# A convolution-attention hybrid block on one core: head sums first in GpSimd's units, last-unit sums on VectorE, TensorE's program as a loop

## The chip, the core and the metric

One core of one Trainium2 chip runs the whole program. The core has TensorE (PE, matmuls; PEld is its weight load), VectorE (DVE), ScalarE (ACT), GpSimd (POOL) and SyncE (SP, which here only issues DMAs). The metric is the device time of one execution in microseconds. All data stays in 32 bit; products that need it are made from a high and a low part of each operand (three matmuls for one).

## What is computed

The input is 16 images of 256 channels and 32 x 32 places, so 1024 tokens of 256 values in each of 16 batches. The reference, cut:

```python
x = conv_attention(x) * gamma + x          # 1x1 convolutions, softmax over channels
t = to_tokens(x)                           # [16, 1024, 256]
t = t + attn(_ln_t(t)); t = t + ffn(_ln_t(t))

def attn(x):                               # 8 heads of 32, two softmaxes each
    q1, k1 = heads(x @ Q1_w.T), heads(x @ K1_w.T + K1_b)
    q2, k2 = heads(x @ Q2_w.T), heads(x @ K2_w.T + K2_b)
    v = heads(x @ V_w.T)
    a1 = softmax(q1 @ k1.T / scale); a2 = softmax(q2 @ k2.T / scale)   # scale = 32 ** 0.5
    o = ((a1 - lam * a2) @ v)              # then heads side by side, 256 channels
    xn = group_norm(o.T, groups=4) * gn_w + gn_b     # mean and variance over 64 channels x 1024 tokens
    return xn.T @ out_w.T + out_b

def ffn(x):                                # router, top 2 of 8 experts, and a shared expert
    combine = zeros(n, 8).at[rows, topk_idx].set(topk_scores)
    y = (silu(x @ W_gate[e]) * (x @ W_up[e])) @ W_down[e]
    return shared(x) + sum(combine[:, e] * y[e])
```

## The kernel before

Each engine has a program of its own, written by hand, and the engines meet at semaphores that count up. VectorE, ScalarE, GpSimd and SP loop over the batches; TensorE's program is written out for all 16 batches (`attention(b)`, then `behind_attention(b)`), so its waits compare with constants.

**The start of a batch.** TensorE makes the projections q1, k1, q2, k2 through a ring of two PSUM slots that VectorE and ScalarE empty ("proj"). k2 is made in two halves behind "proj 2", and VectorE subtracts its high part for each half (`k2_low_part`, L921). Then the first scores of the maximum pass ("score", TensorE L1232) go through the same ring, two slots of 128 x 1024; VectorE reduces each to a row maximum (L803). Between them stand the value products (`values`, L1276), which ScalarE copies out. A "turn" (L1238) transposes the eight columns of maxima; VectorE (L812, L813) and SP's DMAs (`load_aux`) bring them into the stack as rows.

**Units.** A batch has 16 units, one per head and softmax. A unit works on eight key tiles of 128 keys, in four pairs. TensorE forms the transposed scores (L1307) from the stack, with the row maxima subtracted; ScalarE takes the exponential (L548) into one of four buffers (`probs`); TensorE forms the product with the values (`weighted`, L1253). Twelve scores of the maximum pass run ahead for the next unit, so TensorE's L1232 and VectorE's L803 go on in every pair. SP loads the stack of the next unit with five DMAs (`load_stack`, L301), in a queue with all its other transfers.

**Sums.** The softmax's denominators come from sums of the exponentials in two groups, tiles 0 to 3 and 4 to 7. GpSimd adds five times a unit (L401), each 128 x 1024; VectorE makes the first sum of the second group (`pair_sum`, L896); TensorE multiplies the totals by ones (`add_up`, L1260). VectorE takes the reciprocals (L824), scales the products (`head_out`), and GpSimd adds the two softmaxes of a head (`add_head`, L379, in odd units from 3 on, behind the first group's sums). SP writes the finished head to the channel layout (`save_head`, L315). In the last unit, 15, all four sums are GpSimd's, and tiles 6 and 7 go to the ones product directly.

**Behind the attention.** The group norm's two halves (L852 to L879 on VectorE, TensorE's L1202) stand around unit 15's end; ScalarE (L559) and VectorE (L965, L887) write the normalised heads as high and low parts, TensorE adds the residual (L1363) and projects (`project_out`, L1355), and after the token norm the feed-forward layers run, mixed with the next batch's convolutions.

Of the kernel before, what the change touches and what calls it, by code (L numbers as in the profile page):

```python
# [7 lines left out]
F32 = mybir.dt.float32  # L8
# [31 lines left out]
def alone(u):  # L40
# [5 lines left out]
ADDED = [u * NT + kt for u in range(UNITS) for group in sum_groups(u) for kt in group[1:]  # L46
         if u == UNITS - 1 or kt != sum_groups(u)[1][1]]
# [22 lines left out]
def adds(tile):  # L70

    u, kt = divmod(tile, NT)
    upto = max([kt] + [group[1] for group in sum_groups(u) if kt == group[0]])
    return sum(at <= u * NT + upto for at in ADDED)

# [8 lines left out]
VALUES_AT = ((-1,), (0, 1, 2), (3, 4), (5, 6))  # L84
PROJ_BESIDE = ((5, 1), (5, 2), (5, 3), (6, 0), (6, 1), (6, 2), (6, 3), (7, 0))
# [25 lines left out]
VALUES_BEHIND = {("score", 0, q): (tt,) for q, tt in ((0, 0), (1, 1), (2, 2), (3, 3), (5, 4), (6, 5), (7, 6))}  # L111
# [20 lines left out]
RECIP_AT, HEAD_AT = (4, 5), 7  # L132
RECIPS = len(RECIP_AT)
# [5 lines left out]
def build(nc, x, w_split, w_full, out):  # L139
    ctx = ExitStack()  # L140
    with ctx:
# [46 lines left out]
        hh, hl = (stack[:, slot, 0, :].rearrange("p (s n) -> p s n", s=2) for slot in range(2))  # L188
        gu = free[:, 4 * HALF:5 * HALF]
# [38 lines left out]
        proj_hi, k2_full, k2_low = sem("proj_hi"), sem("k2_filled"), sem("k2_low")  # L228
        stack_in = [sem(f"stack_in{s}") for s in range(NST)]
        aux_in = [sem(f"aux_in{s}") for s in range(NST)]  # L230
        st_full, p_ready, pv_done = sem("st_filled"), sem("probs_ready"), sem("pv_done")
        sum_pool, sum_dve, ones_done = sem("sum_by_pool"), sem("pair_sum_by_dve"), sem("ones_done")
# [3 lines left out]
        on_ready, on_hi, on_lo = sem("on_ready"), sem("on_hi"), sem("on_lo")  # L236
        y1_full, y1_act, y1_dve = sem("y1_filled"), sem("y1_by_act"), sem("y1_by_dve")
# [13 lines left out]
        def _(sp):  # L251
# [17 lines left out]
            def batch(b, following):  # L269
                def load_stack(u):  # L270
# [7 lines left out]
                    if u < 2:  # L278
# [8 lines left out]
                        if m == 0:  # L287
                            sp.wait_ge(ring_free, b * len(RING) + RING_AT["proj", 1] + 1)
                        else:
                            sp.wait_ge(k2_low, b * NH + NH)  # L290
# [12 lines left out]
                def load_aux(u):  # L303

                    sp.wait_ge(ring_free, b * len(RING) + RING_AT["turn", u] + 1)
                    for part in range(2):
# [23 lines left out]
                for t in range(CT):  # L330

                    if t == 0:
                        sp.wait_ge(on_hi, b * NH * CT + NH)
# [35 lines left out]
        def _(pool):  # L369
# [4 lines left out]
            with pool.Fori(0, B) as b:  # L374

                def add_head(h):
# [5 lines left out]
                for u in range(UNITS):  # L382
                    for g, group in enumerate(sum_groups(u)):
                        n = u * GROUPS + g
                        total = psums[:, n % NS, :]
                        for kt in group[1:]:
# [3 lines left out]
                            if k - 1 not in ADDED and kt > group[1]:  # L390

                                pool.wait_ge(sum_dve, b * (UNITS - 1) + u + 1)
# [9 lines left out]
                        if g == 0 and u % 2 and u >= 3:  # L402
                            add_head((u - 3) // 2)

        @block.scalar
        def _(act):
# [77 lines left out]
            with act.Fori(0, B) as b:  # L484
# [39 lines left out]
                for k in range(4):  # L524
# [980 lines left out]
```

## Time and profile before

| | |
|---|---|
| median of three executions | 5987.94 us (5986.15 to 5989.47) |
| profiled execution | 5990.82 us |
| span of its trace | 5989.0 us |
| TensorE busy | 5785.5 us, 97% |
| VectorE busy | 4930.1 us, 82% |
| ScalarE busy | 3243.1 us, 54% |
| GpSimd busy | 3142.9 us, 52% |
| mean granted TensorE clock | 0.989 |

The span runs from the first to the last instruction of the trace; the time of an execution has a little more around it. Busy times add up what an engine spends in data instructions; the time of a matmul is partly modelled. In a timeline row the first number is the start, the second how long that group of equal instructions lasted; a bracket at the end gives how long the engine was idle before, and what ended it. Batches differ by little: a batch takes 367.0 to 371.9 us.

### The profile page before, as it was taken

What the parts mean: (1) busy time and instruction counts of PE and PEld (TensorE: products, weight loads), DVE (VectorE), ACT (ScalarE), POOL (GpSimd) and SP (SyncE); (2) the same over time, 40 slices, a digit from 0 to 9 for tenths busy, and PEclk for the clock granted to TensorE, in tenths of its full rate; (3) what the DMA queues carried; (4) which work ended last, traced back from release to release, by engine and by line L of the source; (5) the groups of instructions that cost most, each with busy time, mean ns of one, the idle gap of its engine ahead of it and who ended that gap; (6) DMA issues with size and microseconds to landing.
All of it is one profiled execution on the core that took longest, in us unless ns stands there. A gap on an engine that the chain in (4) does not pass through costs nothing.

```text
span 5989.0 us, 117331 instructions
## 1 busy us (share of the span) xinstructions
PE 5785.5 (97%) x39472; PEld 3692.3 (62%) x39472; DVE 4930.1 (82%) x6807; ACT 3243.1 (54%) x5836; POOL 3142.9 (52%) x1382
## 2 busy tenths in 40 slices
PE   6999999999999999999999999999999999999999
PEld 4566565655656556575665756657566575665656
DVE  5978879688896888979788797887978879788797
ACT  4645546455564555646556465564645646456464
POOL 2816638175380754808448083571835718267282
PEclk8999999999999999999999999999999999999999
DMA  2212222122222222222222221222212222122221
GB/s 77 59 48 61 60 51 58 57 55 60 52 54 62 52 60 55 48 62 58 57 54 48 63 60 55 54 51 59 59 53 56 50 63 59 49 60 48 67 59 47
DMA packets 148810, 338.00 MB, mean 56 GB/s; under 512 B 38624, under 2 KB 61280, under 8 KB 139744
## 3 DMA queue, kind: packets, MB, share of 16 engines
q1 hardware_dynamic: 146656, 329.33, 22.5%
q8 instruction: 313, 5.13, 0.4%
q14 instruction: 305, 2.50, 0.1%
q10 hardware_dynamic: 1536, 1.05, 0.1%
HBM read 90.49 MB, written 17.30 MB: 18 GB/s over the span
## 4 chain that ended last, share of the span: by engine, by line
PE 77%; DVE 8%; issue 6%; DMA 2%; ACT 2%; POOL 2%; SPq 1%; DVEq 0%; POOLq 0%; ACTq 0%
PE psum L1088 18%; PE psum L1307 16%; PE psum L1232 14%; PE psum L1253 14%; PE psum L1400 7%; PE psum L1260 3%; DVE minus_max L803 3%; POOL prob_sums L401 2%; PE psum L1140 1%; PE psum L1355 1%; DMA stack<-stage 1%; DMA prob_sums<-combine_rows_dram 1%; ACT probs L548 1%; PE psum L1238 1%; DVE small L718 1%
## 5 line engine op out<-in xcount | busy, mean ns | idle before, releaser
L548 ACT ACTIVATE probs<-psum 128x512 f32<-128x512 f32 x4096 | 2218.1, 595 | 1264.9 <-PE psum L1307 1222.9
L401 POOL TENSOR_TENSOR prob_sums<-prob_sums,probs 128x1024 f32<-128x1024 f32 x992 | 2362.2, 2381 | 413.8 <-DVE prob_sums L896 306.3
L803 DVE TENSOR_REDUCE minus_max<-psum 128x1 f32<-128x1024 f32 x2048 | 2394.7, 1206 | 164.8 <-PE psum L1232 157.4
L401 POOL TENSOR_TENSOR prob_sums<-probs 128x1024 f32<-128x1024 f32 x272 | 649.6, 2388 | 2314.1 <-ACT probs L548 2313.6
L1307 PE MATMUL psum<-stack 98*128 98x512 f32 x4096 | 1449.0, 434 | 11.6 <-ACT probs L548 7.3
L1232 PE MATMUL psum<-stack 96*128 96x512 f32 x4096 | 1213.8, 407 | 31.6 <-DVE minus_max L803 18.3
L1253 PE MATMUL psum<-probs,v_tokens 128*32 128x256 f32 x16384 | 1118.2, 390 | 0.0
L1307 PEld LDWEIGHTS psum<-stack 98*128 98x128 f32 x4096 | 717.7, 190 | 557.7 <-ACT probs L548 347.1
L1232 PEld LDWEIGHTS psum<-stack 96*128 96x128 f32 x4096 | 719.9, 190 | 307.7 <-DVE minus_max L803 113.0
L1253 PEld LDWEIGHTS psum<-probs,v_tokens 128*32 128x32 f32 x16384 | 458.3, 111 | 467.3 <-issue 225.7
L1088 PE MATMUL psum<-act_hi,w_hi 128*128 128x512 f32 x1730 | 694.5, 401 | 12.6 <-DVE act_lo L782 10.9
L1088 PE MATMUL psum<-act_lo,w_hi 128*128 128x512 f32 x1730 | 683.1, 395 | 0.0
L1088 PE MATMUL psum<-act_hi,w_lo 128*128 128x512 f32 x1730 | 682.6, 395 | 0.0
L603 ACT ACTIVATE probs<-psum 128x512 f32<-128x512 f32 x288 | 172.0, 597 | 685.9 <-PE psum L1088 685.9
L824 DVE RECIPROCAL recip_sum<-psum 128x128 f32<-128x128 f32 x512 | 478.1, 939 | 24.1 <-PE psum L1260 21.1
L1049 DVE SCALAR_TENSOR_TENSOR probs<-probs,psum 128x512 f32<-128x512 f32 x288 | 197.7, 686 | 308.4 <-ACT probs L603 306.6
L1400 PE MATMUL psum<-stack,w_hi 128*128 128x512 f32 x1152 | 419.5, 407 | 8.8 <-DVE stack L1012 8.8
L1088 PEld LDWEIGHTS psum<-act_hi,w_hi 128*128 128x128 f32 x1730 | 325.1, 188 | 118.1 <-DVE act_lo L782 14.7
L1088 PEld LDWEIGHTS psum<-act_lo,w_hi 128*128 128x128 f32 x1730 | 325.8, 188 | 73.3
L1088 PEld LDWEIGHTS psum<-act_hi,w_lo 128*128 128x128 f32 x1730 | 325.6, 188 | 71.7
L896 DVE TENSOR_TENSOR prob_sums<-probs 128x1024 f32<-128x1024 f32 x240 | 329.4, 1372 | 13.6 <-ACT probs L548 13.6
L1260 PE MATMUL psum<-prob_sums,ones 128*32 128x256 f32 x4096 | 323.8, 388 | 2.0 <-POOL prob_sums L401 1.6
(157 smaller groups left out, 4846.9 us busy)
## 6 DMA issues: line engine op xcount, KB each, us to landing
stack<-stage SPq DMA_DIRECT2D x1024, 128.0 KB, 3.0
stack<-stage SPq DMA_DIRECT2D x256, 256.0 KB, 3.1
prob_sums<-combine_rows_dram SPq DMA_DIRECT2D x128, 256.0 KB, 4.0
stage<-combine_rows_dram SPq DMA_DIRECT2D x128, 256.0 KB, 3.3
x_tile<-x_dram SPq DMA_DIRECT2D x34, 512.0 KB, 3.6
x_tile<-o_head SPq DMA_DIRECT2D x480, 32.0 KB, 1.9
stack<-max_rows SPq DMA_DIRECT2D x512, 4.0 KB
y_dram<-residual SPq DMA_DIRECT2D x16, 512.0 KB, 2.8
```

The source lines that it names most:

```text
L401: nc.gpsimd.tensor_tensor(total, first, probs[:, k % NP, :], ALU.add).then_inc(sum_pool, 1)
L548: nc.scalar.activation(probs[:, k % NP, half * HALF:(half + 1) * HALF], ps[:, exp_bank(k) + half, :], ACT.Exp).then_inc(p_ready, 1)
L803: v.tensor_reduce(nm[:, u % 2, q:q + 1], flat_in, AX.X, ALU.max, negate=True).then_inc(ring_free, 1)
L824: v.reciprocal(rec[:, cols], ps[:, 6 + u % 2, CQ + cols.start:CQ + cols.stop]).then_inc(step, 1)
L896: v.tensor_tensor(psums[:, n % NS, :], probs[:, (k - 1) % NP, :], probs[:, k % NP, :], ALU.add).then_inc(sum_dve, 1)
L1049: link(v.scalar_tensor_tensor(gu, th[:, i % 2, :], 1.0, ps[:, bank, :], ALU.add, ALU.mult))
L1088: ins = mm(dst, wt[:, w + kt * wn[0]:w + kt * wn[0] + wn[1]], xx[:, kt, act_cols], start=(first and n == 0), stop=(last and n == 3 * CT - 1))
L1232: last = mm(slot[:, half, :], stack[0:AUX, s, 0, q * P:(q + 1) * P], stack[0:AUX, s, 1, half * HALF:(half + 1) * HALF], start=True, stop=True)
L1253: last = mm(ps[HD * c:HD * c + HD, bank, 0:CQ], vt[:, kt, HD * h:HD * h + HD], probs[:, k % NP, c * CQ:(c + 1) * CQ], start=(kt == 0), sto ...
L1260: ins = mm(ps[HD * c:HD * c + HD, 6 + u % 2, CQ:2 * CQ], ones[:, :], tile[:, c * CQ:(c + 1) * CQ], start=False, stop=last, skip_group_chec ...
L1307: mm(ps[:, exp_bank(k) + half, :], stack[0:KS, s, 1, kt * P:(kt + 1) * P], stack[0:KS, s, 0, half * HALF:(half + 1) * HALF], start=True, s ...
L1400: last = mm(ps[:, t, :], wt[:, col:col + P], hx[:, i % 2, :], start=(e == 0 and n == 0), stop=(e == NE - 1 and n == 2))
```

## The change

The diff has five parts.

1. **Head sums.** In units 3, 5, ... 13 GpSimd's `add_head` stands ahead of the unit's sums, no longer between its two groups. The one for head 6 comes behind unit 14's sums.
2. **Last-unit sums.** GpSimd's loop ends at unit 14. The four sums of unit 15 are VectorE's (`last_sum`), on a semaphore of their own.
3. **Batch start.** k2's second half is made behind score (0, 1). ScalarE copies it raw to the fourth `probs` buffer, GpSimd subtracts its high part. The values move by a place (`VALUES_BEHIND`), and the first weighted product goes into unit 0's first pair (`FIRST_VALUES_AT`). ScalarE issues the second of unit 0's two rows of maxima.
4. **Tail.** VectorE takes the reciprocals of unit 15's first half before it finishes the first half's norm. For channels 128 to 255, first half of the tokens, VectorE writes the high part and ScalarE the normalised value; the other half is as before. TensorE's out projection takes its products in another order. Of the four output copies ScalarE makes three, VectorE one.
5. **TensorE's program.** It is `attention(0)`, `first_heads(0)`, then a loop of three rounds with five batches each, then `second_heads(15)`. The loop's edge lies in the out projection. Waits inside compare with registers.

The diff's core:

```diff
 (GpSimd)
-                for u in range(UNITS):
+                pool.wait_ge(k2_raw, b + 1)
+                pool.wait_ge(proj_hi, b * PROJ_STEPS + 8)
+                nc.gpsimd.tensor_tensor(stage[:, 1, 3, HALF:N].bitcast(F32R), k2_part, stage[:, 0, 3, HALF:N],
+                                        ALU.subtract).then_inc(k2_rest, 1)
+                for u in range(UNITS - 1):
+                    if u % 2 and u >= 3:
+                        add_head((u - 3) // 2)
...
-                        if g == 0 and u % 2 and u >= 3:
-                            add_head((u - 3) // 2)
+                add_head(HEADS - 2)
 (ScalarE)
+                nc.scalar.activation(k2_part, ps[:, 5, :], ACT.Identity, bias=vec(V_K2B)).then_inc(k2_raw, 1)
-                for k in range(4):
+                for k in range(3):
                     copy_values(k)
+                act.wait_ge(ring_free, b * len(RING) + RING_AT["turn", 0] + 1)
+                nc.scalar.dma_start(stack[AUX + 1:AUX + 2, 0, 0, :]...).then_inc(aux_in[0], 16)
+                copy_values(3)
...
-                for half in range(NH):
-                    norm_heads(1, half, xh).then_inc(on_hi, 1)
+                norm_heads(1, 0, on_sb).then_inc(on_first, 1)
+                norm_heads(1, 1, xh).then_inc(on_hi, 1)
 (VectorE)
+                        if u == UNITS - 1:
+                            for g, at in (((0, 1),), ((0, 2),), ((1, 4),), ())[pair]:
+                                last_sum(g, at)
                 norm_variance(0)
+                sum_recips(UNITS - 1, 0)
                 norm_rest(0)
-                for part in range(RECIPS):
-                    sum_recips(UNITS - 1, part)
+                sum_recips(UNITS - 1, 1)
...
+                norm_by_dve(0, xh).then_inc(on_hi_dve, 1)
+                norm_low(0, 1)
+                dve.wait_ge(on_hi_dve, b + 1)
+                norm_low(1, 0)
+                norm_by_dve(1, on_sb).then_inc(on_ready, 1)
+                dve.wait_ge(on_ready, b + 1)
+                norm_low(1, 1)
 (TensorE)
-VALUES_BEHIND = {("score", 0, q): (tt,) for q, tt in ((0, 0), (1, 1), (2, 2), (3, 3), (5, 4), (6, 5), (7, 6))}
+VALUES_BEHIND = {("score", 0, q): (q - 1,) for q in range(2, NT)}
+VALUES_BEHIND["proj", 2] = (0,)
+FIRST_VALUES_AT = ((0,), (1, 2), (3, 4), (5, 6))
...
-            for b in range(B):
-                attention(b)
-                behind_attention(b)
+            attention(0)
+            first_heads(0)
+            with pe.Fori(0, (B - 1) // 5) as fifth:
+                for n in range(5):
+                    second_heads(fifth * 5 + n)
+                    attention(fifth * 5 + n + 1)
+                    first_heads(fifth * 5 + n + 1)
+            second_heads(B - 1)
```

The order of the instructions shows what moved. On GpSimd in an odd unit, before (L401 are the unit's sums, L379 the head sum):

```order
L401 TENSOR_TENSOR prob_sums<-prob_sums,probs 128x1024 [waits sum_by_pool]
L378 ISA
L379 TENSOR_TENSOR o_head<-o_head,route 128x256 [waits o_free]
L392 REGISTER_ALU
L393 REGISTER_ALU [waits pair_sum_by_dve]
L399 REGISTER_ALU [waits probs_ready]
L401 TENSOR_TENSOR prob_sums<-prob_sums,probs 128x1024 [waits sum_by_pool]
```

and in the changed kernel, in the same unit (L423 are the sums, L399 the head sum):

```order
L398 REGISTER_ALU
L399 TENSOR_TENSOR o_head<-o_head,route 128x256 [waits o_free]
L415 REGISTER_ALU
L418 REGISTER_ALU [waits probs_ready]
L423 TENSOR_TENSOR prob_sums<-probs 128x1024 [waits ones_done]
L415 REGISTER_ALU
L421 REGISTER_ALU [waits probs_ready]
L423 TENSOR_TENSOR prob_sums<-prob_sums,probs 128x1024 [waits sum_by_pool]
```

The head sum went from behind the third sum, where the wait for VectorE's pair sum follows it, to ahead of the first.

On TensorE at the start of a batch, behind the third projection, before (L1232 are scores, L1276 values):

```order
L1232 MATMUL psum<-stack 128x512 [waits stack_in0,ring_free]
L1232 MATMUL psum<-stack 128x512
L1276 MATMUL psum<-w_hi,act_hi 128x256
L1276 MATMUL psum<-w_lo,act_hi 128x256
L1276 MATMUL psum<-w_hi,act_lo 128x256
```

and in the changed kernel (L1285 are scores, L1141 here k2's second half, L1332 values):

```order
L1285 MATMUL psum<-stack 128x512 [waits stack_in0,ring_free]
L1285 MATMUL psum<-stack 128x512
L1285 MATMUL psum<-stack 128x512 [waits ring_free]
L1285 MATMUL psum<-stack 128x512
L1141 MATMUL psum<-act_hi,w_hi 128x512
L1141 MATMUL psum<-act_hi,w_lo 128x512
```

The second score follows the first directly, and k2's second half stands behind both.

On TensorE in the out projection of the changed kernel, at the edge of the loop (L1397 are products of the projection):

```order
L1397 MATMUL psum<-act_lo,w_hi 128x512 [waits on_lo]
L1397 MATMUL psum<-act_lo,w_hi 128x512
L1512 UNCONDITIONAL_BRANCH
L1512 ISA
L1397 MATMUL psum<-act_hi,w_hi 128x512 [waits on_hi_by_dve]
L1397 MATMUL psum<-act_hi,w_lo 128x512
```

Before, no branch stood in TensorE's program. The body of the loop holds 8955 matmuls and 2472 register operations; the loop is entered once and goes back twice.

## Rows read from the trace of the kernel before

**Rows 1.** Page, busy time, share of the span and instructions of each engine.

```profile
PE 5785.5 (97%) x39472; PEld 3692.3 (62%) x39472; DVE 4930.1 (82%) x6807; ACT 3243.1 (54%) x5836; POOL 3142.9 (52%) x1382
```

**Rows 2.** Stretches of batches: start, unit 0, units 1-14; unit 0 elsewhere, twice.

```profile
core 0: us, PE busy (x) PEld busy (x) DVE busy (x) ACT busy (x) POOL busy (x), PEclk, DMA share, GB/s
1935.26:1949.80 14.54, 12.87 (x75) 10.35 (x75) 13.55 (x15) 3.08 (x5) 0.00 (x0) 1.00 0.48 101
1949.80:1965.17 15.37, 14.52 (x99) 7.90 (x97) 12.31 (x13) 8.68 (x16) 8.89 (x4) 0.89 0.02 5
1965.17:2153.68 188.51, 187.48 (x1522) 109.05 (x1518) 173.87 (x195) 117.17 (x216) 161.75 (x72) 1.00 0.27 59
...
2319.24:2333.33 14.09, 13.05 (x98) 7.17 (x96) 12.34 (x13) 8.68 (x16) 8.75 (x4) 1.00 0.02 6
...
837.44:854.22 16.78, 15.94 (x98) 8.77 (x96) 12.16 (x13) 8.79 (x16) 8.72 (x4) 0.80 0.02 5
```

**Rows 3.** Timeline of an odd unit: VectorE, GpSimd, TensorE; last, a head sum alone.

```profile
3939.53 1.20 DVE L896 TENSOR_TENSOR prob_sums<-probs 128x1024 f32<-128x1024 f32 x1
3940.66 2.34 DVE L803 TENSOR_REDUCE minus_max<-psum 128x1 f32<-128x1024 f32 x2
...
3946.31 2.36 DVE L803 TENSOR_REDUCE minus_max<-psum 128x1 f32<-128x1024 f32 x2 [0.39 <-PE psum L1232]
...
3934.76 4.86 POOL L401 TENSOR_TENSOR prob_sums<-prob_sums,probs 128x1024 f32<-128x1024 f32 x2
3939.56 1.77 POOL L379 TENSOR_TENSOR o_head<-o_head,route 128x256 f32<-128x256 f32 x1
...
3942.81 1.09 PE L1232 MATMUL psum<-stack 96*128 96x512 f32 x4
...
2069.17 0.73 POOL L379 TENSOR_TENSOR o_head<-o_head,route 128x256 f32<-128x256 f32 x1
```

**Rows 4.** Timeline of VectorE in unit 14 of a batch: its pair sum.

```profile
2163.12 2.87 DVE L896 TENSOR_TENSOR prob_sums<-probs 128x1024 f32<-128x1024 f32 x1 [0.85 <-ACT probs L548]
```

**Rows 5.** Timelines of TensorE and SP in unit 4; last, the waits table.

```profile
2014.14 1.17 PE L1232 MATMUL psum<-stack 96*128 96x512 f32 x4 [1.03 <-DMA stack<-stage]
...
2004.72 2.45 SPq L315 DMA_DIRECT2D x_tile<-o_head  x4
2007.31 4.27 SPq L301 DMA_DIRECT2D stack<-stage  x5
...
PE psum L1232 <- DMA stack<-stage: 9.3, 17, 1.3
```

**Rows 6.** Timelines of VectorE and TensorE at a batch start; last two from units.

```profile
1937.14 0.74 DVE L921 SCALAR_TENSOR_TENSOR stage<-psum,w_full,stage 128x512 fp32r<-128x512 f32 x1
...
1945.95 0.27 PE L1238 MATMUL psum<-w_full,minus_max 128*8 128x128 f32 x1 [0.80 <-DVE minus_max L803]
...
1951.48 0.73 PE L1232 MATMUL psum<-stack 96*128 96x512 f32 x2 [0.40 <-DVE minus_max L803]
...
1953.14 0.98 PE L1307 MATMUL psum<-stack 98*128 98x512 f32 x2 [0.45 <-ACT probs L548]
...
1960.63 1.07 PE L1253 MATMUL psum<-probs,v_tokens 128*32 128x256 f32 x16
...
1967.26 0.64 PE L1253 MATMUL psum<-probs,v_tokens 128*32 128x256 f32 x8
```

**Rows 7.** Timelines of TensorE and VectorE at the tail of the same batch.

```profile
2181.43 0.64 PE L1260 MATMUL psum<-prob_sums,ones 128*32 128x256 f32 x8 [0.18 <-POOL prob_sums L401]
...
2189.43 0.74 PE L1355 MATMUL psum<-act_lo,w_hi 128*128 128x512 f32 x2 [1.06 <-DVE act_lo L887]
...
2181.75 0.16 DVE L877 RECIPROCAL small<-small 128x1 f32<-128x1 f32 x1 [2.82 <-ACT small L553]
...
2182.56 1.77 DVE L824 RECIPROCAL recip_sum<-psum 128x128 f32<-128x128 f32 x2 [0.19 <-DVE small L879]
```

**Rows 8.** Waits table, ScalarE's way back; register operations of one line of ScalarE.

```profile
ACT L495 <- issue: 30.8, 15, 2.2
...
L547 ACTq ALU_OP  x4080: 35/35/35, 101.9 to 5869.1; - x195
```

More of the change, by code:

```diff
@@ L305, in load_aux @@
                     sp.wait_ge(ring_free, b * len(RING) + RING_AT["turn", u] + 1)
-                    for part in range(2):
+                    for part in range(2 if u else 1):
                         sp.dma_start(stack[AUX + part:AUX + part + 1, u % NST, 0, :].bitcast(F32)
@@ L1283, in attention @@
                     ring_step(item)
[L1284 to L1287 removed]
+                    if item in (("proj", 2), ("score", 0, 1)):
+                        half = int(item[0] == "score")
+                        split_mm(ps[:, 4 + half, :], W_QK + 3 * CT * C, (C, P),
+                                 slice(half * HALF, (half + 1) * HALF)).then_inc(k2_full, 1)
                     for tt in VALUES_BEHIND.get(item, ()):
@@ L1317, in attention @@
                                 add_up(*late)
-                        for at in VALUES_AT[pair]:
-                            if u * NT + at >= 0:
-                                weighted(*divmod(u * NT + at, NT))
+                        for at in VALUES_AT[pair] if u else FIRST_VALUES_AT[pair]:
+                            weighted(*divmod(u * NT + at, NT))
                         if pair == 3:
@@ L1328, in attention, with project_out, first_heads, second_heads @@
                 add_up(UNITS - 1, 1)
-            def behind_attention(b):
+            def project_out(b, kt, half, low):
+                if low:
+                    pe.wait_ge(on_lo, b * NH * CT + NH * kt + half + 1)
+                elif (kt, half) == (1, 0):
+                    pe.wait_ge(on_hi_dve, b + 1)
+                else:
+                    pe.wait_ge(on_hi, b * 3 + NH * kt + half + 1 - kt)
+                cols = slice(half * HALF, (half + 1) * HALF)
+                for k in (2 * half, 2 * half + 1):
+                    w = W_O + kt * C + (k % 2) * P
+                    for n, (wt, xx) in enumerate(((wh, xl),) if low else ((wh, xh), (wl, xh))):
+                        last = mm(ps[:, k, :], wt[:, w:w + P], xx[:, kt, cols],
+                                  start=False, stop=(kt == CT - 1 and low))
+                    if kt == CT - 1 and low:
+                        last.then_inc(y1_full, 1)
+            def first_heads(b):
+                pe.wait_ge(res_in, b * CT + CT)
+                pe.wait_ge(g_var, b * CT + 1)
+                for k in range(4):
+                    mm(ps[:, k, :], ident(), res[:, k % 2, k // 2 * HALF:(k // 2 + 1) * HALF], start=True, stop=False)
+                project_out(b, 0, 0, False)
+                norm_groups(b, 1)
+                project_out(b, 0, 1, False)
+                project_out(b, 0, 0, True)
+            def second_heads(b):
                 def layer_norm():
                     tokens(b)
-                    pe.wait_ge(y1_act, b * 2 + 2)
-                    pe.wait_ge(y1_dve, b * 2 + 2)
+                    pe.wait_ge(y1_act, b * 3 + 3)
                     conv_vk(b + 1)
```

132 lines of the change are left out of this document (69 added, 63 removed).

## The prediction

> **What bounds the kernel now.** I read the busy times first: TensorE is busy 97% of the span [rows 1], so a microsecond counts only if TensorE itself gets rid of it, waits less, or gets a faster clock. Then I cut one of the 16 batches into stages [rows 2]: 14.5 us of batch start, 15.4 us of unit 0, 188.5 us of units 1 to 14. In the last TensorE is busy 187.5 of 188.5 us at full clock. Those units have no idle time to win apart from a few waits, but they can lose: VectorE is busy 173.9 us there and GpSimd 161.8 us, and both feed TensorE. The start is the other way round: VectorE is busy 13.55 of 14.54 us, TensorE 12.87.
>
> Unit 0 shows three lengths over the batches [rows 2]: 14.09 us at a granted clock of 1.00, 15.37 at 0.89 and 16.78 at 0.80. TensorE drops from 2.4 to 1.2 GHz for part of the unit. Of the 16 batches 7 look like the first, 4 like the second, 5 like the third: 4 x 1.28 + 5 x 2.69 = 18.6 us in the whole run.
>
> The sum below is made against the profiled execution, 5990.82 us (span 5989.0). The median is 5987.94, so 2.9 is taken off at the end.
>
> **Batch start and unit 0: -13.3 us.** VectorE loses one 0.74 us k2 subtraction between its reductions [rows 6]. ScalarE's raw copy and GpSimd's subtraction take its place: ScalarE is busy 3.1 of 14.5 us there, and GpSimd not at all [rows 2], so that is hidden. The 0.74 does not arrive whole, since the first score still waits for its stack DMA. Moving the reductions up one by one, and putting k2's second half where TensorE would wait for a ring slot, the transpose that now waits 0.80 for the last maximum [rows 6] comes 0.4 earlier. In unit 0 the first weighted product moves into the idle 0.40 to 0.45 us ahead of the third score tile [rows 6]; its cost, 1.07 less 0.64 [rows 6], is 0.43 for eight matmuls. Together 0.83 x 16 = 13.3. Bounds: 0 (the idle shifts to the next ring slot) and -19 (the 0.74 arrives whole: 1.17 x 16). ScalarE's DMA issue for the unit's second row is hidden in its idle time; uncovered it would cost about 0.6 us, as a DMA issue on SP takes (2.45 for four [rows 5]), 10 us in all, inside the range below.
>
> **Clock in unit 0: -14 us.** The fall comes right behind the waits of 0.40 and 0.45 us [rows 6] at the unit's start, and the edit fills them. Seven batches have the same waits and keep the clock, so they are not the whole reason. I take three quarters of the 18.6: -14; bounds 0 and -18.6.
>
> **Stack loads: -11 us.** SP sends the finished head (issued at 2004.72) ahead of the next unit's stack (2007.31, 4.27 us for five issues), and TensorE's next score waits 1.03 us for it [rows 5]. The waits table has 9.3 us in 17 such waits [rows 5]. It counts matmuls; a wait that a weight load takes is not in it, so I take a little more. With the head summed first in GpSimd's unit, SP sends the head before the units meet, and the load can move up by the 2.6 us between the two issues, more than the 1.03 that was lacking. Bounds -9.3 and, with the 1.03 in each of 16 batches, -16.5.
>
> **Head sum ahead of the third add: +30 us.** This is the price of the same edit. In an odd unit GpSimd's two adds end at 3934.76 + 4.86 = 3939.62, and VectorE's pair sum begins at 3939.53 and takes 1.20: it comes exactly when GpSimd is through [rows 3]. The head sum, now behind it, shows 1.77 there because it waits for the pair sum; alone it takes 0.73 [rows 3], with the gap to the next add an estimated 0.79. That the two exclude each other can be seen in unit 14, where the pair sum falls into GpSimd's adds and takes 2.87 instead of 1.20 [rows 4]. With the head first, the three adds end 0.79 later and the pair sum waits 0.77. Behind it on VectorE are the two reductions at 3940.66; the scores at 3942.81 need the first of their ring slots free, with some 0.3 us to spare [rows 3]. So TensorE loses about 0.47 us in each of units 3, 9, 11 and 13; in units 5 and 7, which carry projections and last longer, the adds have room. 4 x 16 x 0.47 = 30. The other end is 0: VectorE is idle 0.39 us once per unit [rows 3] and may catch up before TensorE is short. Upper bound 35, at 0.55 a unit. I take 30, since the idle 0.39 stands behind the place where the scores are wanted, not ahead of it.
>
> The Trainium skill, "SBUF — State Buffer", section "Who interferes with whom", says that a VectorE instruction with two SBUF inputs shares a read port with GpSimd and that whoever issues first has it for the whole instruction. The trace agrees in the 2.87 [rows 4]; by that rule the edit gives the port to GpSimd longer, and the +30 stays.
>
> **Last-unit sums and tail: +2 us.** GpSimd ends the last sum just too late: TensorE waits 0.18 us for it [rows 7]. VectorE needs 1.2 us where GpSimd needs 2.4, so that wait goes: -0.18 x 16 = -2.9. But VectorE now reads the last unit's first sum of denominators before it finishes the first half's norm. That reciprocal cannot start before the last ones product ends, at about 2182.07, and takes 0.89; the norm's step stood at 2181.75 [rows 7], so ScalarE's norm of the first half and its DMA issues behind it come some 1.2 us later. TensorE bridges most of it with the residual's eight matmuls, and its wait of 1.06 for the low part [rows 7] is relieved since VectorE now makes the second half's high part itself. I take +0.5 for out projection, -0.2 for output copies (split 3 to 1 now), net +0.3 with the first term's 0.18 off: +0.12 x 16 = 2. Bounds -8 and +8 (half a microsecond a batch either way).
>
> **The loop: 0 us.** ScalarE's program already is such a loop, and its way back costs 2.05 us a time (30.8 in 15) [rows 8]. On TensorE there are three such jumps, into the loop and twice back; uncovered 6.2 us. They stand in the out projection, where TensorE has to wait for the norm anyway (1.06 us before [rows 7]), and its program runs ahead of the array there, so I count 0; bounds 0 and 6.2. Register operations are new: 2472 in a body of five batches, run three times, 7416 in all. On ScalarE such an operation takes 35 ns [rows 8]. All of it exposed would be 260 us; at 0 each lies under the matmul that runs ahead of it. TensorE's program runs ahead of the array, and a wait that is already met costs nothing there; I take 0, the nearest case for an engine that is 97% busy with matmuls of 0.2 us and more.
>
> The Trainium skill, "Runtime: NRT & Kernel Launch", section "Instruction fetch mechanics", says that a taken branch out of the prefetched window forces a fetch before anything goes on, and for that reason kernels are better unrolled: it speaks against this loop. The trace agrees with a stall, 2.05 us on ScalarE [rows 8]. "Advanced Engine Details and Errata", section "Control Flow Timing", gives 108 ns for a compare and branch; by that figure three jumps would be an estimated 0.3 us. Neither changes the sum.
>
> **Sum.** -13.3 - 14 - 11 + 30 + 2 + 0 = -6.3 us: 5984.5 on the profiled execution's scale, 5982 on the median's.
>
> **Rivals.** A, VectorE's idle time absorbs the pair sum's wait: the +30 is gone, 5982 - 30 = 5952. For it: the 0.39 us of idle time in every unit [rows 3]. Against: TensorE has only 0.3 to spare. Chance 0.25.
>
> B, the other side: TensorE's register operations are exposed. If one in ten, 7416 / 10 x 35 ns = 26 us: 6008. For it: the weight loads of TensorE follow one another without a gap, and a wait's register must be computed in program order just ahead of its matmul; unit after unit runs at 99% busy [rows 2], so nothing takes it up. Against: ScalarE carries 4080 such operations at line 547 alone [rows 8], beside its exponentials, without a wait of its own for them in the table. It decides from 12 us on, that is 1.6 ns for each of the 7416. Chance 0.14.
>
> C, the clock stays down in unit 0 as before (+14) and out projection starts a further 0.5 us late in every batch (+8): 5982 + 22 = 6004. For it: nine batches fall and seven with the same waits don't, so the waits may have little to do with it. Against: nothing else idle stands before the fall. Chance 0.16.
>
> **How the numbers follow.** The forecast has 0.45. Its own range, from the clock's bounds (-5 to +14), the start's (-6 to +13) and the tail's, is 5966 to 5996, as they will hardly all fall on one side. The measurement can tell some 0.2%, 12 us, from no change: faster is below 5976, slower above 6000. The forecast gives 0.13 of its 0.45 to faster and 0.02 to slower, its own ends; A gives all of its 0.25 to faster; B 0.12 to slower; C, at 6004 just beyond the line, 0.10. Faster 0.38, slower 0.24, same 0.38. The range is 5945 to 6010: it takes in A's and B's times, and leaves out what lies beyond them, some 2 in 10.
>
> **What would show it.** (1) In the start: the transpose's wait shorter than 0.80, the stage 0.4 us shorter. (2) Unit 0 near 13.7 us at clock 1.00 in nearly all batches. (3) No wait of the score for the stack DMA. (4) Units 3, 9, 11 and 13 half a microsecond longer than units 2, 8, 10 and 12, and the pair sum in them near 2 us long. (5) The last ones product waits for nothing; the first half's low part is later. (6) No gap of TensorE put down to "issue" but at three places. If (4) fails, A holds; if all units are longer alike, B; a clock below 1.00 in unit 0, C.

## The result, and the profile after

The changed kernel takes 5974.06 us (median of 20 runs, 5968.47 to 5980.94), the kernel before 5987.43 us in as many; the ratio is 0.998, with an interval of 0.9974 to 0.9987. The change gains 13.4 us, where 6 were forecast; the time lies in the forecast's range. The profiled executions differ by as much: spans of 5975.4 and 5989.0 us. The page of the changed kernel, busy times and the chain of waits:

```profile
PE 5774.6 (97%) x39472; PEld 3682.5 (62%) x39472; DVE 5003.3 (84%) x6839; ACT 3258.7 (55%) x5868; POOL 2957.9 (50%) x1334
PE 79%; DVE 10%; issue 6%; DMA 2%; ACT 2%; SPq 0%; DVEq 0%; ACTq 0%
```

TensorE has 11 us less work time than in [rows 1] with the same number of matmuls; the mean granted clock is 0.992, where it was 0.989. GpSimd has dropped out of the chain; its share went to VectorE. The sixth batch (it starts at 1925) by stages: start, unit 0, units 1 to 13, units 14 and 15 with the end, out projection. The columns are those of [rows 2].

```profile
1925.39:1939.55 14.16, 13.05 (x73) 10.82 (x74) 13.44 (x14) 3.57 (x6) 1.29 (x1) 1.00 0.49 104
1939.55:1953.55 14.00, 13.09 (x99) 7.12 (x97) 12.26 (x13) 8.68 (x16) 8.66 (x4) 1.00 0.02 5
1953.55:2142.49 188.94, 188.20 (x1521) 109.08 (x1517) 175.63 (x194) 117.18 (x216) 157.94 (x72) 1.00 0.28 60
2142.49:2171.84 29.35, 26.79 (x239) 13.33 (x236) 24.55 (x29) 18.53 (x34) 16.66 (x8) 0.88 0.02 6
2171.84:2187.23 15.39, 11.41 (x38) 7.30 (x35) 9.51 (x25) 5.46 (x9) 0.00 (x0) 0.89 0.25 79
```

Start and unit 0 are shorter than in [rows 2], unit 0 at full clock. TensorE's transpose in that start, and the third score tile of unit 0 with the product now ahead of it, the rows that answer to [rows 6]:

```profile
1935.69 0.27 PE L1291 MATMUL psum<-w_full,minus_max 128*8 128x128 f32 x1 [0.60 <-DVE minus_max L834]
...
1942.37 0.64 PE L1306 MATMUL psum<-probs,v_tokens 128*32 128x256 f32 x8
1942.94 0.95 PE L1363 MATMUL psum<-stack 98*128 98x512 f32 x2
```

The transpose waits 0.20 us less, and the 0.45 ahead of the score tile is filled; the 0.40 ahead of the maximum pass's score [rows 6] is still there. The stretch that the prediction calls units 1 to 14 ends where unit 14 begins, so it holds units 1 to 13; it grew by 0.4 us. The out projection of 15.39 us is one of two; the other fourteen take 10.99.

The starts of the first matmul of every stage in all 16 batches of the two traces give the whole account:

| stage, all 16 batches | forecast us | measured us |
|---|---|---|
| batch start | -6.4 | -5.8 |
| unit 0 (product moved, clock) | -20.9 | -19.7 |
| units 1 to 14 (stack loads -11, head sum +30) | +19 | +19.6 |
| unit 15, out projection without jumps, token norm | +2 | -14.7 |
| jumps of the loop, register operations | 0 | +9.0 |
| the rest (feed-forward, lead-in) | 0 | -2.0 |
| sum | -6.3 | -13.6 |

In the first two rows the forecast's 13.3 is divided as its own text does, 0.40 and 0.43 a batch. The fourth row is -14.4 in unit 15, +1.8 in the out projection and -2.1 in the token norm, where -2.9, +8 and -3.2 were forecast. The batch start is counted from its first score on. Just ahead of it, where k2's second half stood, the first value products now stand, and behind them a wait for the first score's stack DMA; counted from there, the start is shorter by 0.42 us a batch and not by 0.36.

**Head sum.** In every batch of the changed kernel units 4, 10 and 12 take 14.1 us and unit 14 takes 12.6, where an undisturbed one takes 13.5 and 12.1. The end of unit 3 and the beginning of unit 4, on VectorE, GpSimd and TensorE:

```profile
1991.29 1.85 DVE L930 TENSOR_TENSOR prob_sums<-probs 128x1024 f32<-128x1024 f32 x1
1993.06 2.34 DVE L834 TENSOR_REDUCE minus_max<-psum 128x1 f32<-128x1024 f32 x2
...
1987.19 4.86 POOL L423 TENSOR_TENSOR prob_sums<-prob_sums,probs 128x1024 f32<-128x1024 f32 x2
1993.37 4.83 POOL L423 TENSOR_TENSOR prob_sums<-prob_sums,probs 128x1024 f32<-128x1024 f32 x2 [1.32 <-DVE prob_sums L930]
...
1994.59 0.63 PE L1285 MATMUL psum<-stack 96*128 96x512 f32 x2
1995.45 0.73 PE L1285 MATMUL psum<-stack 96*128 96x512 f32 x2 [0.23 <-DVE minus_max L834]
```

The pair sum lasts 1.85 us, 1.20 in [rows 3], since GpSimd's adds end at 1992.05. The reductions come late, and in the first pair of unit 4 the second score waits for a ring slot. In [rows 3] both scores ran in one piece (1.09, x4). The bracket's 0.23 is less than what the unit loses, since ends of matmuls are modelled; the length of the unit as a whole is the measure.

**The jump.** TensorE's out projection in a batch without a jump (1810) and with one (2182), then the waits table, and the loop's branch with its shortest, median and longest duration in ns:

```profile
1810.56 0.50 PE L1397 MATMUL psum<-act_hi,w_hi 128*128 128x512 f32 x1 [1.00 <-DVE act_hi L1014]
...
2182.32 0.50 PE L1397 MATMUL psum<-act_hi,w_hi 128*128 128x512 f32 x1 [3.87 <-issue]
2182.66 0.40 PE L1397 MATMUL psum<-act_hi,w_lo 128*128 128x512 f32 x1
2185.43 0.63 PE L1397 MATMUL psum<-act_hi,w_lo 128*128 128x512 f32 x1
...
PE psum L1397 <- issue: 7.9, 2, 4.0
...
L1512 PEldq COMPARE_BRANCH  x3: 82/4841/5019, 2177.3 to 5863.9; - x3
```

The jump stops TensorE for 3.87 us where it would have waited 1.00, and behind the stop matmuls last 0.63 instead of 0.40: the clock has fallen. So 10.99 became 15.39 and 15.56. The branch itself is on record with 4.84 and 5.02 us where it goes back, and with 0.08 us the last time, where it does not. The way into the loop costs nothing: batch 0 has 10.99.

The loops of the other engines show that a way back has no one price. From the branch to the engine's next instruction it takes 0.23 to 0.26 us on GpSimd and 0.25 to 0.31 on SP, whose loops have 259 and 238 instructions a round in the trace, 2.4 to 2.7 on ScalarE (940) and 2.8 to 3.0 on VectorE (888), and 4.9 and 5.1 on TensorE (27332).

**The tail.** TensorE, ScalarE, GpSimd and VectorE in unit 15 of the changed kernel, in a batch at full clock:

```profile
3270.22 0.39 PE L1255 MATMUL psum<-small,w_full 128*128 128x4 f32 x2 [2.09 <-DVE small L888]
...
3270.05 1.09 ACT L579 ACTIVATE probs<-psum 128x512 f32<-128x512 f32 x2 [1.34 <-POOL prob_sums L423]
...
3265.12 4.82 POOL L423 TENSOR_TENSOR prob_sums<-prob_sums,probs 128x1024 f32<-128x1024 f32 x2 [1.31 <-ACT probs L579]
...
3265.20 2.34 DVE L883 COPY small<-small 128x8 f32<-128x8 f32 x1
3267.64 2.32 DVE L886 SCALAR_TENSOR_TENSOR small<-small 128x8 f32<-128x8 f32 x1
```

TensorE still waits 2.09 us in unit 15. GpSimd's last two sums of unit 14 run until 3269.94, and meanwhile two tiny VectorE steps of 128 x 8 last 2.3 us each. What follows the wait is new: GpSimd has no more sums to make, and the end comes 14.06 us after unit 15's first matmul, where it took 15.8 to 16.0 us before at the same clock. The kernel before, ScalarE and TensorE at the end of such a unit (16.04 us, clock 1.00):

```profile
3284.30 1.08 ACT L548 ACTIVATE probs<-psum 128x512 f32<-128x512 f32 x2 [1.62 <-POOL prob_sums L401]
...
3285.43 0.64 PE L1260 MATMUL psum<-probs,ones 128*32 128x256 f32 x8 [1.20 <-ACT probs L548]
...
3286.67 0.64 PE L1260 MATMUL psum<-prob_sums,ones 128*32 128x256 f32 x8 [0.16 <-POOL prob_sums L401]
```

GpSimd's sums keep ScalarE from a free buffer for 1.62 us, and TensorE waits 1.20 us for ScalarE's exponential and then 0.16 for the last sum. The batch of [rows 7] has a clock of 0.89 in unit 15: there TensorE itself is late, and only the last 0.18 shows.

### The profile page after: what moved, and what is told of

Read it like the earlier page. It is cut to its first block, busy times and chain, and to the rows that moved or that the text cites. A ratio compares the mean times of both kernels' runs of the same rounds, so it can differ in the third digit from the quotient of the medians.

```text
span 5975.4 us, 124404 instructions
## 1 busy us (share of the span) xinstructions
PE 5774.6 (97%) x39472; PEld 3682.5 (62%) x39472; DVE 5003.3 (84%) x6839; ACT 3258.7 (55%) x5868; POOL 2957.9 (50%) x1334
## 4 chain that ended last, share of the span: by engine, by line
PE 79%; DVE 10%; issue 6%; DMA 2%; ACT 2%; SPq 0%; DVEq 0%; ACTq 0%
PE psum L1141 18%; PE psum L1363 16%; PE psum L1285 15%; PE psum L1306 14%; PE psum L1463 7%; DVE minus_max L834 5%; PE psum L1313 4%; PE psum L1193 1%; PE psum L1397 1%; PE psum L1332 1%; PE psum L1291 1%; DMA prob_sums<-combine_rows_dram 1%; DMA stack<-stage 1%; DVE small L749 1%; DVE small L886 1%
## 5 line engine op out<-in xcount | busy, mean ns | idle before, releaser
L423 POOL TENSOR_TENSOR prob_sums<-prob_sums,probs 128x1024 f32<-128x1024 f32 x960 | 2288.2, 2384 | 474.3 <-DVE prob_sums L930 394.8
L1285 PE MATMUL psum<-stack 96*128 96x512 f32 x4096 | 1219.6, 406 | 39.3 <-DVE minus_max L834 28.9
L393 POOL TENSOR_TENSOR stage<-probs,stage 128x512 fp32r<-128x512 f32 x16 | 20.7, 1291 | 2143.2 <-ACT probs L545 2143.2
L1285 PEld LDWEIGHTS psum<-stack 96*128 96x128 f32 x4096 | 713.9, 189 | 323.4 <-DVE minus_max L834 143.0
L423 POOL TENSOR_TENSOR prob_sums<-probs 128x1024 f32<-128x1024 f32 x240 | 574.2, 2393 | 272.6 <-ACT probs L579 272.6
L1141 PE MATMUL psum<-act_hi,w_hi 128*128 128x512 f32 x1730 | 694.3, 401 | 12.8 <-DVE act_lo L813 10.9
L1141 PE MATMUL psum<-act_lo,w_hi 128*128 128x512 f32 x1730 | 682.9, 395 | 0.0
L1141 PE MATMUL psum<-act_hi,w_lo 128*128 128x512 f32 x1730 | 682.5, 395 | 0.0
L1141 PEld LDWEIGHTS psum<-act_hi,w_hi 128*128 128x128 f32 x1730 | 325.1, 188 | 118.8 <-DVE act_lo L813 14.7
L1141 PEld LDWEIGHTS psum<-act_lo,w_hi 128*128 128x128 f32 x1730 | 325.5, 188 | 73.6
L1141 PEld LDWEIGHTS psum<-act_hi,w_lo 128*128 128x128 f32 x1730 | 325.6, 188 | 71.8
L930 DVE TENSOR_TENSOR prob_sums<-probs 128x1024 f32<-128x1024 f32 x240 | 355.8, 1482 | 14.0 <-ACT probs L579 14.0
```

The source lines that it names most:

```text
L423: nc.gpsimd.tensor_tensor(total, first, probs[:, k % NP, :], ALU.add).then_inc(sum_pool, 1)
L930: v.tensor_tensor(psums[:, n % NS, :], probs[:, (k - 1) % NP, :], probs[:, k % NP, :], ALU.add).then_inc(sum_pair, 1)
L1141: ins = mm(dst, wt[:, w + kt * wn[0]:w + kt * wn[0] + wn[1]], xx[:, kt, act_cols], start=(first and n == 0), stop=(last and n == 3 * CT - 1))
L1285: last = mm(slot[:, half, :], stack[0:AUX, s, 0, q * P:(q + 1) * P], stack[0:AUX, s, 1, half * HALF:(half + 1) * HALF], start=True, stop=True)
```

## The experiments

Numbers of units are means over 16 batches of the run's trace, from first matmul to first matmul; "unit 15" goes to the residual's first matmul. The times are medians. The kernel before, timed beside each run, took 5983.9 to 5986.8 us, so a difference between the totals of two runs is good to some 3 us; what a unit gains is read from the traces.

**Head sums back between the groups.** The changed kernel with

```diff
-                    if u % 2 and u >= 3:
-                        add_head((u - 3) // 2)
                     for g, group in enumerate(sum_groups(u)):
...
+                        if g == 0 and u % 2 and u >= 3:
+                            add_head((u - 3) // 2)
```

> The changed kernel with one part undone: the head sum stands between the two groups of sums again. Theory H (the head sum ahead of the third add makes the pair sum, and with it the scores of the next unit, late): units 4, 10 and 12 go from 14.10 us in every batch back to a mean of 13.80 with the stack-load waits of before in some batches, unit 14 from 12.65 to 12.15; 48 x 0.30 + 16 x 0.5 = 22 us less than the changed kernel, about 5952. Rival L (register operations in TensorE's loop lengthen these units): they stay at 14.10 and the time at 5974.

Measured: 5965.43 us (5958.28 to 5974.82). Unit 4 fell to 13.86, unit 10 to 13.87, unit 12 to 13.67, varying from 13.5 to 15.0 as before, and unit 14 to 12.15. The waits for the stack came back:

```profile
PE psum L1285 <- DMA stack<-stage: 17.6, 31, 1.8
```

(8.6 in 16 in the changed kernel, all at the batch starts, where k2's second half no longer covers the first score's DMA.) H holds in the units: the head sum makes the extra time, and the rival L falls, since the loop is still there. The total moved by 9 us and not by 22, because unit 15 went to 16.40, with the clock at 0.80 in eight batches instead of three, and at 1.00 in none. Why it falls more often here is open.

**TensorE's program written out.** The changed kernel with

```diff
-            with pe.Fori(0, (B - 1) // 5) as fifth:
-                for n in range(5):
-                    second_heads(fifth * 5 + n)
...
+            for n in range(B - 1):
+                second_heads(n)
+                attention(n + 1)
+                first_heads(n + 1)
```

> The changed kernel with TensorE's program written out for all batches again, everything else as changed. Theory J (only the two jumps back cost, 4.4 and 4.6 us in the out projection of batches 5 and 10): out projection 10.99 in all 16 batches, all units as in the changed kernel within 0.05 us, time 9 us less, about 5965. Rival R (register operations cost too, one in ten exposed at 35 ns): units and feed-forward stage get shorter too, 26 us more, about 5939.

Measured: 5966.87 us (5962.10 to 5971.40). The out projection takes 10.99 in all 16 batches, 9.0 us less in sum; units 1 to 14 differ by 2 us in sum out of 3225. J holds, R falls: 7416 register operations cost nothing that can be seen. Unit 0 takes 14.09 here, 14.01 with the loop.

**Five rounds of three batches.** The changed kernel with `Fori(0, (B - 1) // 3)` and `range(3)`.

> The changed kernel with TensorE's loop as five rounds of three batches, so four jumps back and not two. Theory J (each jump back costs some 4.5 us in the out projection where it stands): out projection 15.4 to 15.6 us in batches 3, 6, 9 and 12, two more than the changed kernel, 9 us more, about 5983. Rival B (the cost goes by the size of the body that is jumped over): about 2.7 us at each of the four, time as the changed kernel, 5974 to 5976.

Measured: 5983.92 us (5979.70 to 5991.16). The four batches have 15.94, 15.37, 16.79 and 15.76; the others stay at 10.98. The waits table of this run:

```profile
PE psum L1397 <- issue: 16.7, 4, 4.4
```

J again, with 5.0 us for each jump: between three and five batches the cost goes by the number of jumps, not by the size of the body.

**First weighted product alone.** The kernel before with

```diff
-                        for at in VALUES_AT[pair]:
-                            if u * NT + at >= 0:
-                                weighted(*divmod(u * NT + at, NT))
+                        for at in VALUES_AT[pair] if u else FIRST_VALUES_AT[pair]:
+                            weighted(*divmod(u * NT + at, NT))
```

> The kernel before with one part added: the first weighted product stands in unit 0's first pair. Theory F (it fills the 0.4 us waits, and these waits are what the clock falls behind): unit 0 about 14.05 us at clock 1.00 in all 16 batches, 18 to 20 us less than before, about 5968. Rival K (the new order of k2 and the values in the batch start keeps the clock up): unit 0 still has three lengths, mean 15.2 less at most 0.4; 0 to 7 us less, about 5984.

Measured: 5976.35 us (5971.69 to 5979.68), 10 less than the kernel before beside it (5986.84), and 14.7 less in the traces. Unit 0 is at full clock in all 16 batches; start and unit 0 together lose 18.6 us, just what the fallen clock had cost. Unit 15 and the feed-forward stages took 4 us back. Two batches that took 16.8 us before, and the next transpose of TensorE in the first:

```profile
836.73:850.82 14.09, 13.08 (x98) 7.06 (x96) 12.33 (x13) 8.69 (x16) 8.76 (x4) 1.00 0.02 6
1573.13:1587.23 14.10, 13.09 (x98) 7.07 (x97) 12.35 (x13) 8.68 (x16) 8.76 (x4) 1.00 0.02 6
...
844.07 0.27 PE L1239 MATMUL psum<-w_full,minus_max 128*8 128x128 f32 x1 [0.61 <-DVE minus_max L804]
```

The kernel before, the same transpose in a batch at full clock:

```profile
2326.58 0.27 PE L1238 MATMUL psum<-w_full,minus_max 128*8 128x128 f32 x1 [0.18 <-DVE minus_max L803]
```

A unit 0 at full clock takes 14.09 us with the product and without it. The 0.45 that was filled comes back as 0.43 more at this transpose, 4 us later, where VectorE's reductions decide. So the filled gap saves nothing by itself; the whole gain is the clock.

**First weighted product late.** The reverse: the changed kernel with `FIRST_VALUES_AT = ((), (0, 1, 2), (3, 4), (5, 6))`.

> The changed kernel with one part undone: the first weighted product goes back to unit 0's second pair. Theory F (this placement alone keeps the clock up in unit 0): unit 0 shows 14.1 to 16.8 us again at clocks from 1.00 to 0.80, mean some 15.2, 19 us more, about 5993. Rival K (the new order of the batch start is enough as well): unit 0 near 14.1 to 14.4 in all batches, 0 to 7 us more, 5974 to 5981.

Measured: 5988.11 us (5985.70 to 5991.47). Six of 16 batches fall again, to 15.37 and 16.79:

```profile
468.86:485.65 16.79, 15.94 (x98) 8.70 (x97) 12.20 (x13) 8.79 (x16) 8.75 (x4) 0.80 0.02 4
837.92:851.92 14.00, 13.06 (x98) 7.21 (x96) 12.26 (x13) 8.68 (x16) 8.66 (x4) 1.00 0.02 5
```

Both ways F holds: the place of eight matmuls, in the idle 0.45 us ahead of the third score tile, is what keeps the clock up in unit 0. It isn't the amount of idle time, which is 1.0 us in the unit at full clock either way. The lower mean (14.76, not 15.24) leaves open whether the new batch start helps a little: six batches against nine is too few to tell.

**Last-unit sums back on GpSimd.** The changed kernel with the last unit in `ADDED` again, GpSimd's loop to unit 15, and without `last_sum`.

> The changed kernel with GpSimd making the four sums of the last unit again. Theory S (the 14 us that unit 15 lost come from VectorE's faster sums, GpSimd's chain being what ended unit 15 in every batch): unit 15 with its end back to a mean near 16.4, 14 us more than the changed kernel, about 5988. Rival T (they come from the order of reciprocals and norm): unit 15 stays at 15.5, at most 3 us more (the 0.18 us wait for the last sum).

Measured: 5989.16 us (5987.92 to 5990.97). Unit 15 takes 16.26, 12.3 us more in sum than the changed kernel. S holds for most of the 14 us. Without VectorE's sums the whole change would be no gain.

**Norm before reciprocals.** The changed kernel with `norm_rest(0)` ahead of `sum_recips(UNITS - 1, 0)` again.

> The changed kernel with one part undone: VectorE finishes the first half's norm before it takes the reciprocals of unit 15's first part. Theory N (the prediction's term: the order costs the out projection 0.5 us a batch): out projection 10.5 outside the jumps, 8 us less, about 5966. Rival M (the residual's eight matmuls cover the later norm, and the earlier reciprocal brings the last head forward): out projection 10.99 or up to 0.9 longer, since the second half's norm comes later; 5974 to 5988.

Measured: 5974.81 us (5966.83 to 5982.34). The out projection takes 10.84 instead of 10.99 outside the jumps, 2 us in sum; unit 15 stays at 15.54. N's mechanism is there at a third of its size; the total is that of the changed kernel and can't tell.

**Stack load first.** The kernel before with

```diff
                     if u and u - 1 + NST < UNITS:
                         load_stack(u - 1 + NST)
+                    if u % 2 == 0 and u >= 4:
+                        save_head((u - 4) // 2)
                     if u + 1 < UNITS:
                         load_aux(u + 1)
-                    if u % 2 and u >= 3:
-                        save_head((u - 3) // 2)
+                save_head(HEADS - 2)
```

> The kernel before with one part added: SP issues the next unit's stack load ahead of the finished head's DMA. The head sum stays where it was. Theory Q (the waits in units 4, 10 and 12 come only from the head's place in SP's queue): units 4, 10 and 12 at 13.50 in every batch, mean before 13.81; 48 x 0.31 = 15 us less, about 5972. Rival V (the load waits for its buffer, not for the queue, or the late head delays the next head): units 4, 10 and 12 still vary, time about 5987.

Measured: 5979.65 us (5978.09 to 5982.58) beside 5986.12 before, ratio 0.9992 (0.9982 to 1.0001). Unit 4 is 13.48, unit 10 13.48, unit 12 13.54 in all batches, 14.9 us less in sum; Q holds. Units 5, 11 and 13 took back 4.7 of it, so units 1 to 14 gained 10.9 and the trace 11.6. The interval of the total just takes in no change, so the gain is read from the trace.

**These together.** The changed kernel with heads back, stack load first, and TensorE's program written out.

> The changed kernel with three edits: head sums back between the groups, stack load ahead of the head's DMA in SP's queue, TensorE's program written out. If theories H, Q and J hold together: units 4, 10 and 12 at 13.50, unit 14 at 12.15, unit 15 with its end 16.4 as with the head sums back alone, out projection 10.99 throughout; against the changed kernel -29 (units 4, 10, 12) - 8 (unit 14) + 14 (unit 15) - 9 (jumps) = -32 us, about 5942. Rival: the stack load is late for another reason, units 4, 10 and 12 stay at 13.80; about 5956.

Measured: 5947.17 us (5943.67 to 5952.64). Units 4, 10 and 12 at 13.5, unit 14 at 12.14, out projection at 10.99 as the theories say. Unit 15 is at 15.54, where 16.4 was expected: six of 16 batches keep the clock. Two of its batches:

```profile
315.31:329.64 14.33, 11.98 (x134) 6.02 (x131) 13.12 (x17) 10.25 (x19) 5.41 (x3) 1.00 0.04 11
3243.51:3260.36 16.85, 14.52 (x135) 7.27 (x131) 13.34 (x17) 10.22 (x19) 5.42 (x3) 0.80 0.04 9
```

Unit 15 is worth 2.5 us more or less by the clock alone, and the wait of 2.1 us stands ahead of the fall. That led to the next.

**VectorE also makes unit 14's last sums.** The run before with

```diff
+LATE = (6, 7)
+LAST_ADDED = [(UNITS - 2) * NT + kt for kt in LATE]
...
+                    if u == UNITS - 2 and kt in LATE:
+                        late_sum(kt)
...
-                        if (u, pair) == (NORM_AT[0], NORM_AT[1] + 1):
+                        if (u, pair) == (NORM_AT[0], NORM_AT[1] + 2):
                             norm_groups(b, 0)
```

and `late_sum`, which adds tile 6 or 7 to the total on VectorE.

> As the run before, and VectorE also makes the last two sums of unit 14 (tiles 6 and 7), and TensorE's small group norm product stands one pair later in unit 15. Theory C (unit 15 is held by GpSimd's chain of unit 14: TensorE waits 2.1 us there, and the clock falls behind that wait): unit 15 with its end goes from 16.4 to about 13.5 to 14 at clock 1.00, 16 x 2.5 = 40 us less than the run before, about 5902. Rival D (VectorE, busy 13 us in unit 15 already, becomes the bound with 2.4 us more): unit 15 stays near 15.5, about 5930.

Measured: 5884.59 us (5884.36 to 5886.82); the ratio to before is 0.9837 (0.982 to 0.9853). The whole unit 15 of this run, TensorE's group norm product, and VectorE's sums and small steps:

```profile
3214.40:3226.41 12.01, 11.93 (x135) 6.00 (x131) 11.43 (x19) 10.00 (x19) 0.73 (x1) 1.00 0.05 13
...
3220.38 0.28 PE L1273 MATMUL psum<-small,w_full 128*128 128x4 f32 x2
...
3214.61 2.55 DVE L982 TENSOR_TENSOR prob_sums<-prob_sums,probs 128x1024 f32<-128x1024 f32 x2
3217.48 0.16 DVE L887 COPY small<-small 128x8 f32<-128x8 f32 x1
3217.75 0.65 DVE L890 SCALAR_TENSOR_TENSOR small<-small 128x8 f32<-128x8 f32 x1
```

TensorE is busy 11.93 of 12.01 us, at full clock in all 16 batches. C holds and D falls, and more was there than C said (12.0 where 13.5 to 14 were expected): VectorE's own busy time in unit 15 fell from 13.1 to 11.4 although it makes two sums more, because the 128 x 8 steps no longer wait for GpSimd's sums (2.34 became 0.16). The 0.65 still stands beside a head sum of GpSimd's, 0.73 us from 3217.64 on.

**The sums without the later product.** The same with the group norm product in its old place.

> The fastest run so far (e8) with TensorE's small group norm product back in its old place, pair 1 of unit 15; VectorE still makes unit 14's last sums. Theory C1 (the sums alone end the wait): TensorE waits some 0.9 us at the group norm product instead of 2.1, unit 15 with its end near 12.0 to 12.5, about 5888. Rival C2 (the place of the product matters as much, and behind a remaining wait the clock falls again): unit 15 14 us or more in many batches, about 5915.

Measured: 5908.98 us (5902.49 to 5913.97). Unit 15 takes 13.06 in 14 batches and 14.6 in two, with this wait left:

```profile
1773.78 0.39 PE L1273 MATMUL psum<-small,w_full 128*128 128x4 f32 x2 [1.04 <-DVE small L892]
```

Between the two theories: of the 56.8 us that unit 15 lost from the run with 15.54 to the fastest, the sums bring 36.6, the product's place 20.2.

## Why the prediction came out as it did

**Batch start, unit 0 and clock: right in sum, in unit 0 partly by luck.** Forecast -27.3, measured -25.5. The start is as forecast (-6.4, measured -5.8); the transpose waits 0.60 us where it waited 0.80 [rows 6]. In unit 0 the clock is at 1.00 in all 16 batches: that the moved product cures it was an estimate of three quarters, and the two runs with the product alone and without it show that it cures all of it, 18.5 us where 14 was forecast. So rival C falls. But the step "its cost ... is 0.43 for eight matmuls", 6.9 us in all, brought nothing: what the term had as its bound 0 came true, the idle time shifted, here to the next transpose. Unit 0 takes 14.01 us, not the 13.7 of sign (2), and 14.09 with the program written out. What the clock gave beyond the estimate made up for most of it.

**Stack loads: right in the cause, a little small.** Forecast -11. The run with the load first takes 14.9 us out of units 4, 10 and 12, inside the term's bounds. Sign (3), no wait of the score for the stack DMA, holds in the units and not at the batch starts, where such waits are new: 8.6 us in 16. That is the first score's wait which, by the prediction's own text, keeps the 0.74 from arriving whole.

**Head sum: right in the mechanism, too small, and one unit further on.** Forecast 0.47 us in each of units 3, 9, 11 and 13. The pair sum is late there (1.85 us), but the score that needs its ring slot is in the first pair of the next unit, so units 4, 10, 12 and 14 are longer: 0.6 us each against 13.5 for the first three, and 0.5 for unit 14, 28.8 + 7.8 = 37 us against 30. Less 14.9 for the loads that is the 22 us measured in these four. Read by its letter, sign (4) failed and would have pointed to A: units 3, 9, 11 and 13 are as long as before. The pair sum ends 0.65 late and the unit grows by 0.6, so the "0.3 us to spare" wasn't there, and VectorE's idle 0.39 us absorbed next to nothing: rival A falls; the clause that it stands behind the place where the scores are wanted was the right one. The Trainium skill, "SBUF — State Buffer", section "Who interferes with whom", says that the engine which issues second waits for the whole of the other's instruction; the trace agrees here in the 1.85, and in unit 15 in the two steps of 2.3 us beside GpSimd's sums, which took 0.16 with GpSimd idle and 0.65 beside its shorter head sum.

**Tail: wrong.** Forecast +2, measured -14.7. The step that failed is "TensorE waits 0.18 us for it, so that wait goes". The 0.18 was read in a batch whose clock had fallen, and it was only the last of the waits in a chain: at full clock GpSimd's sums also cost the 1.20 us ahead of it. With GpSimd's four adds of 2.4 us each gone, unit 15 is some 1.8 us shorter at full clock. At 0.89 or 0.90 it is shorter by less, 15.4 to 15.7 us where it took 16.0 to 16.5, since before the change GpSimd's chain hid most of what a fallen clock costs; the mean is 0.9 shorter. The run with GpSimd's sums restored gives 12.3 of the 14.4 us in unit 15 back. The other half of the term, +0.5 for out projection from the order of the reciprocals, measured 0.15 in its run.

**Loop: wrong.** Forecast 0, at most 6.2; measured 9.0. The jump on TensorE costs 4.4 to 4.6 us (in the run with four jumps up to 5.8), not ScalarE's 2.05. That price was the step that failed: one engine's way back was taken for another's, though in the same trace GpSimd's takes 0.23 and VectorE's 2.8 to 3.0. And it wasn't hidden, as the wait that was to cover it is 1.00 us and the clock falls behind the stop. That register operations are free was right, so rival B falls: the runs with the program written out and with three batches move by the jumps alone. The Trainium skill, "Runtime: NRT & Kernel Launch", section "Instruction fetch mechanics", warns of a fetch stall at a taken branch that leaves the prefetched window; the trace agrees with a stall where the loop is long, 2.4 us and more, and with next to none (0.23) where it is short. That it is a fetch no run shows. The 108 ns of "Advanced Engine Details and Errata", section "Control Flow Timing", is not what such a jump costs here: the stop was 3.87 us. Nearer to it is the branch that does not jump, 82 ns.

The two wrong terms point opposite ways, -16.7 and +9, and that is why the sum missed by 7 us only. That is luck, as it is in units 1 to 14, where +7 for the head sum met -4 for the loads and -2 elsewhere. The rest's -2.0 us was not forecast; feed-forward stages are 0.2 us a batch shorter in the traces with the loop than in those without, and the cause stays open.

## What to carry to other kernels

A wait of 0.2 us at the end of a chain says nothing of what the chain's engine costs: price the engine's whole stretch, from the first thing that it holds up, and read it in a batch at full clock too, as a slow TensorE hides the others' chains. An idle time of TensorE costs more than its length where the clock falls behind it. So a few matmuls put into a gap can pay by the clock alone, even where the idle time only moves elsewhere, as in unit 0. Price a loop's way back from the engine that is to take it. When two engines exclude each other, take the short steps of one out of the long steps of the other; who does a sum matters less than what it blocks.

## What was not expected of the hardware

A jump back on TensorE stopped it for about 4 us (3.87 and 4.0 in one trace, up to 4.4 with four), on ScalarE 2.05, on GpSimd next to nothing (0.23 from the branch on), and the way into the loop cost nothing. The clock fell behind the same wait in some batches and not in others: unit 15 of the changed kernel shows 14.06, 15.5 and 16.7 us at 1.00, 0.89 and 0.80 with the same 2.1 us wait ahead. With the wait gone it did not fall in any of 16 batches; with 1.0 to 1.1 left, in two. In unit 0 the same 1.0 us of idle time comes with a fall in nine of 16 batches or in none, by where it stands.
